# A graph attention layer on one core: hi and lo halves of the values in one product, bias rows added by DMA, every engine's order rewritten

## The diff under test

The high and low halves of the values lie side by side in one tile (32 high, two extra columns, 32 low). For seven heads one matmul of 66 columns makes p_hi·v_hi and p_hi·v_lo into separate columns of `mixed`; the eighth head keeps three matmuls, since 8 times 66 columns of f32 do not fit in the bank. VectorE scales the low columns in place (`scale_lower`) and adds them to `attended` (`add_lower`); the bank is free after that. The rows bo and bf2 are no longer held in SBUF: a DMA started by GpSimd reads the row from DRAM for all partitions and accumulates into the hidden state, 16 such DMAs for each row. Low parts change engines: all of the normalised inputs' and of the attended values' now on GpSimd, and three of every eight of the hidden layer's (f = 1, 5, 7) on VectorE. The orders of all five lists are new.

```diff
-    VW = HD + 2
+    VW = 2 * HD + 2
+    WIDE = H - 1
...
-        v = sb("v_hi", [P, U, H, VW], F16), sb("v_lo", [P, U, H, VW], F16)
+        v = sb("v", [P, U, H, VW], F16)
...
             def add_bias(k, u):
                 h = hid[:, bass.ds(u * U, U), :]
-                row = (bo_row, bf2_row)[k]
-                pool.tensor_tensor(h, h, row[:, :].unsqueeze(1).to_broadcast([P, U, D]), ALU.add)\
-                    .then_inc(bias_added[k], 1)
+                b = (bo, bf2)[k]
+                pool.dma_start(h, b.rearrange("(a c n) -> a c n", a=1, c=1).to_broadcast([P, U, D]), accum_op=ALU.add)\
+                    .then_inc(bias_added[k], 16)
...
             def mix_values(u, j):
                 s = j % 2
-                v_hi, v_lo = v
                 for n in range(H):
                     cols, h = chunk(n), head_of(n)
-                    accumulate(mixed[:, h * VW:h * VW + HD + 1],
-                               [(p_hi[s][:, cols], v_hi[:, j, h, 0:HD + 1]), (p_hi[s][:, cols], v_lo[:, j, h, 0:HD + 1]),
-                                (p_lo[s][:, cols], v_hi[:, j, h, 0:HD + 1])])
+                    at, values = h * VW, v[:, j, h, :]
+                    if h < WIDE:
+                        pe.matmul(mixed[:, at:at + VW], p_hi[s][:, cols], values, start=True, stop=False,
+                                  skip_group_check=True)
+                    else:
+                        pe.matmul(mixed[:, at:at + HD + 2], p_hi[s][:, cols], values[:, 0:HD + 2], start=True, stop=False,
+                                  skip_group_check=True)
+                        pe.matmul(mixed[:, at:at + HD], p_hi[s][:, cols], values[:, HD + 2:VW], start=False, stop=False,
+                                  skip_group_check=True)
+                    pe.matmul(mixed[:, at:at + HD + 1], p_lo[s][:, cols], values[:, 0:HD + 1], start=False, stop=True,
+                              skip_group_check=True)
...
+            lower = mixed[:, 0:WIDE * VW].rearrange("p (h d) -> p h d", d=VW)[:, :, HD + 2:VW]
+
+            def scale_lower(u, j):
+                dve.tensor_tensor(lower, lower, recip[:, 0:WIDE].unsqueeze(2).to_broadcast([P, WIDE, HD]), ALU.mult)                    .then_inc(lower_scaled, 1)
+
+            def add_lower(u, j):
+                h = att[:, j, 0:WIDE * HD].rearrange("p (h d) -> p h d", d=HD)
+                dve.tensor_tensor(h, lower, h, ALU.add).then_inc(att_summed, 1)
```

More of the change, by code:

```diff
@@ L750, in opening @@
-                pool.wait_ge(h_hi_ready, 32)
-                h_lo_part(3, 7)
-            def iteration(i):
+                pool.wait_ge(norm_hi_ready[1], 5)
+                norm_lo(1, 3, 0)
+                pool.wait_ge(norm_hi_ready[1], 6)
+                norm_lo(1, 3, 1)
+            def iteration(i):
+                pool.wait_ge(p_hi_ready, i * 4 - 22)
+                p_lo_part(i - 6, 1)
+                pool.wait_ge(val_hi, i * 2 - 10)
+                val_lo_part(i - 6, 1)
+                p_lo_part(i - 6, 2)
+                pool.wait_ge(moments[0], i - 2)
+                inv_std(0, i - 3)
+                pool.wait_ge(norm_hi_ready[0], i * 2 - 9)
+                norm_lo(0, i - 4, 0)
+                pool.wait_ge(h_hi_ready, i * 8 - 55)
+                h_lo_part(i - 7, 0)
+                pool.wait_ge(p_hi_ready, i * 4 - 20)
+                p_lo_part(i - 6, 3)
+                att_lo(i - 6, 0)
+                pool.wait_ge(h_hi_ready, i * 8 - 53)
+                h_lo_part(i - 7, 2)
+                pool.wait_ge(h_hi_ready, i * 8 - 52)
+                h_lo_part(i - 7, 3)
+                pool.wait_ge(h_hi_ready, i * 8 - 51)
+                h_lo_part(i - 7, 4)
+                pool.wait_ge(att_T_hi, i * 2 - 10)
+                pool.wait_ge(aT_ready[1], i * 32 - 176)
+                att_lo(i - 6, 1)
+                pool.wait_ge(h_hi_ready, i * 8 - 49)
+                h_lo_part(i - 7, 6)
+                norm_lo(0, i - 4, 1)
+                add_bias(1, i - 7)
+                pool.wait_ge(bias_added[0], i * 16 - 80)
+                add_bias(0, i - 5)
+                pool.wait_ge(val_hi, i * 2 - 9)
@@ L788, in iteration @@
-                pool.wait_ge(h_hi_ready, i * 8 - 40)
-                h_lo_part(i - 6, 7)
-            def closing():
+                pool.wait_ge(norm_hi_ready[1], i * 2 - 13)
+                norm_lo(1, i - 6, 0)
+                pool.wait_ge(norm_hi_ready[1], i * 2 - 12)
+                norm_lo(1, i - 6, 1)
+            def closing():
+                pool.wait_ge(p_hi_ready, 42)
+                p_lo_part(10, 1)
+                pool.wait_ge(p_hi_ready, 43)
+                p_lo_part(10, 2)
+                pool.wait_ge(val_hi, 22)
+                val_lo_part(10, 1)
+                pool.wait_ge(moments[0], 14)
+                inv_std(0, 13)
+                pool.wait_ge(bias_added[0], 176)
+                add_bias(0, 11)
+                norm_lo(0, 12, 0)
+                pool.wait_ge(p_hi_ready, 44)
+                p_lo_part(10, 3)
+                h_lo_part(9, 0)
+                pool.wait_ge(att_T_hi, 21)
+                att_lo(10, 0)
+                norm_lo(0, 12, 1)
+                h_lo_part(9, 2)
+                pool.wait_ge(h_hi_ready, 76)
+                h_lo_part(9, 3)
+                pool.wait_ge(att_T_hi, 22)
+                pool.wait_ge(aT_ready[1], 336)
+                att_lo(10, 1)
+                add_bias(1, 9)
+                h_lo_part(9, 4)
+                pool.wait_ge(h_hi_ready, 79)
+                h_lo_part(9, 6)
+                pool.wait_ge(val_hi, 23)
+                val_lo_part(11, 0)
@@ L1181, in opening @@
+                gelu(0, 1, flex[1])
+                act.wait_ge(ff1_done, 3)
+                gelu(0, 2, flex[0])
+                h_hi_part(0, 0)
+                act.wait_ge(att_summed, 6)
+                att_hi(1, 0)
+                act.wait_ge(gelu_done, 2)
+                h_hi_part(0, 1)
+                adj_weight(2, flex[2])
+                act.wait_ge(ff1_done, 4)
+                gelu(0, 3, flex[1])
                 act.wait_ge(shift_T, 5)
                 rows_of_shift(2, 0)
-                gelu(0, 2, flex[1])
@@ L1184, in opening @@
[L1184 to L1189 removed]
+                h_hi_part(0, 2)
+                act.wait_ge(h_lo_pool, 1)
+                gelu(0, 4, flex[0])
+                act.wait_ge(gelu_done, 4)
+                h_hi_part(0, 3)
+                act.wait_ge(gelu_done, 5)
+                h_hi_part(0, 4)
+                act.wait_ge(h_lo_ready, 1)
@@ new lines, in opening @@
+                act.wait_ge(ff1_done, 6)
+                gelu(0, 5, flex[2])
+                act.wait_ge(gelu_done, 6)
+                h_hi_part(0, 5)
+                act.wait_ge(ff1_done, 7)
+                act.wait_ge(h_lo_pool, 2)
+                gelu(0, 6, flex[1])
+                act.wait_ge(att_summed, 8)
+                act.wait_ge(aT_ready[0], 48)
+                att_hi(1, 1)
+                act.wait_ge(gelu_done, 7)
+                h_hi_part(0, 6)
+                act.wait_ge(ff1_done, 8)
@@ L1406, in iteration @@
-            def iteration(i):
+            def iteration(i):
+                act.wait_ge(shift_T, i * 2 - 10)
+                rows_of_shift(i - 6, 1)
+                act.wait_ge(norm_lo_pool[0], i * 2 - 10)
+                normalise(0, i - 4, 1)
+                act.wait_ge(offset_ready[1], i - 6)
+                normalise(1, i - 7, 0)
+                act.wait_ge(logit_moved, i * 4 - 21)
+                exp_of(i - 6, 2)
+                act.wait_ge(normed[1], i * 2 - 13)
+                norm_hi(1, i - 7, 0)
+                normalise(1, i - 7, 1)
+                act.wait_ge(normed[1], i * 2 - 12)
+                norm_hi(1, i - 7, 1)
@@ L1514, in closing @@
                 exp_of(10, 3)
                 table_of(ACT.Gelu)
-                act.wait_ge(qk, 47)
-                qk_hi_part(11, 2, flex[1])
+                act.wait_ge(qk, 48)
+                qk_hi_part(11, 3, flex[1])
+                act.wait_ge(ff1_done, 73)
+                gelu(9, 0, flex[0])
+                norm_hi(0, 12, 1)
+                act.wait_ge(ff1_done, 74)
+                gelu(9, 1, flex[2])
+                act.wait_ge(gelu_done, 73)
+                h_hi_part(9, 0)
@@ new lines, in closing @@
+                h_hi_part(9, 2)
+                att_hi(10, 0)
+                act.wait_ge(ff1_done, 76)
+                gelu(9, 3, flex[2])
+                rows_of_shift(11, 0)
+                act.wait_ge(gelu_done, 76)
+                h_hi_part(9, 3)
+                act.wait_ge(ff1_done, 77)
+                act.wait_ge(h_lo_pool, 46)
+                gelu(9, 4, flex[1])
+                act.wait_ge(gelu_done, 77)
+                h_hi_part(9, 4)
+                act.wait_ge(h_lo_ready, 28)
@@ L1613, in closing @@
                 gelu(10, 2, flex[2])
+                act.wait_ge(qk, 52)
+                qk_hi_part(12, 3, flex[1])
+                act.wait_ge(p_ready, 48)
+                p_hi_part(11, 3)
```

(180 more changed lines are left out.)

3337 lines of the change are left out of this document (1632 added, 1705 removed).

## What the kernel has to compute

```python
normed = layernorm(hidden, g1, b1)
q, k, v = normed @ Wq + bq, normed @ Wk + bk, normed @ Wv + bv      # split into heads
logits = einsum('bhnd,bhmd->bhnm', q, k) / sqrt(32) + (2*adj - 1)
weights = softmax(logits) * (0.25 + 0.75*adj)
weights = weights / maximum(weights.sum(-1), 1e-6)
attended = einsum('bhnm,bhmd->bhnd', weights, v)                    # heads joined again
hidden = hidden + attended @ Wo + bo
h2 = layernorm(hidden, g2, b2)
out = hidden + gelu(h2 @ Wf1 + bf1) @ Wf2 + bf2
```

## The kernel as it stood

| what | value |
|---|---|
| time, median of 3 | 665.84 us |
| profiled execution, its own time | 668.27 us |
| its span | 666.5 us |
| PE busy | 633.8 us (95%) |
| ACT busy | 530.5 us (80%) |
| POOL busy | 516.8 us (78%) |
| DVE busy | 498.1 us (75%) |
| mean busy share of DMA engines in the slices of the span | 0 to 8 tenths, mostly 2 to 4 |
| PE in the chain that ended last | 49% |

### Its profile

The page is one execution under the profiler, slowest core; times in us unless marked ns, Lnnn a source line. Parts: engine busy times, 40 slices in busy tenths (PEclk is TensorE's granted clock), DMA queues, the critical chain, the costliest instruction groups (busy, mean ns, idle before and its releaser), DMA issues.

```text
span 666.5 us, 19894 instructions
## 1 busy us (share of the span) xinstructions
PE 633.8 (95%) x8228; PEld 443.7 (67%) x8228; DVE 498.1 (75%) x878; ACT 530.5 (80%) x841; POOL 516.8 (78%) x424
## 2 busy tenths in 40 slices
PE   5887799999999999999999999899999999999997
PEld 4654467576767758576776858576676767668655
DVE  5888897687888878788878888678787767767310
ACT  5677789788898889889898888888896798778661
POOL 2476689979888797988879797785978966786943
PEclk9987899999999999999999999999999999999999
DMA  8515042233342432323243333336502324311230
GB/s 214 173 50 112 1 81 65 62 84 95 91 64 73 95 77 50 79 75 75 71 94 79 73 68 79 56 73 81 97 18 48 65 48 84 55 41 33 64 95 32
DMA packets 129340, 49.52 MB, mean 74 GB/s; under 512 B 102016, under 2 KB 129024, under 8 KB 129280
## 3 DMA queue, kind: packets, MB, share of 16 engines
q1 hardware_dynamic: 128464, 47.87, 33.6%
q10 hardware_dynamic: 816, 0.79, 0.4%
HBM read 16.13 MB, written 8.39 MB: 37 GB/s over the span
## 4 chain that ended last, share of the span: by engine, by line
PE 49%; POOL 23%; issue 11%; ACT 8%; DMA 4%; DVE 3%; SPq 2%; POOLq 0%; DVEq 0%; ACTq 0%
PE flex L2028 27%; PE flex L2146 12%; POOL h_lo L580 7%; POOL p_lo L568 5%; PE mixed L2028 3%; POOL rstd L549 3%; POOL v_lo L563 2%; POOL minus_mean L546 2%; ACT nrm L1002 2%; PE logit L2106 2%; DMA nT_lo<-n_lo 2%; POOL hid L558 1%; POOL var_eps L547 1%; DMA aT_lo<-a_lo 1%; PE mixed L2016 1%
## 5 line engine op out<-in xcount | busy, mean ns | idle before, releaser
L568 POOL TENSOR_TENSOR p_lo<-p,p_hi 128x1024 f16<-128x1024 f32 x64 | 139.0, 2173 | 68.4 <-ACT p_hi L1037 68.2
L580 POOL TENSOR_TENSOR h_lo<-h,h_hi 128x512 f16<-128x512 f32 x128 | 147.8, 1174 | 39.2 <-ACT h_hi L1047 35.4
L2146 PE MATMUL flex<-wf_hi,h_hi 128*128 128x256 f16 x512 | 139.7, 273 | 1.2 <-ACT h L1043 0.8
L2146 PE MATMUL flex<-wf_hi,h_lo 128*128 128x256 f16 x512 | 139.5, 273 | 0.0
L2146 PE MATMUL flex<-wf_lo,h_hi 128*128 128x256 f16 x512 | 139.5, 273 | 0.0
L1043 ACT ACTIVATE h<-flex,bias_folded 128x512 f32<-128x512 f32 x128 | 87.5, 686 | 38.1 <-PE flex L2028 30.7
L2028 PE MATMUL flex<-nT_hi,wf_hi 128*128 128x512 f16 x256 | 97.2, 380 | 4.0 <-DMA nT_lo<-n_lo 3.6
L2028 PE MATMUL flex<-nT_hi,wf_lo 128*128 128x512 f16 x256 | 97.0, 379 | 0.0
L2028 PE MATMUL flex<-nT_lo,wf_hi 128*128 128x512 f16 x256 | 97.0, 379 | 0.0
L3043 DVE TENSOR_TENSOR p<-e,weight 128x1024 f32<-128x1024 f32 x64 | 84.2, 1331 | 3.7 <-ACT e L1034 3.6
L3038 DVE TENSOR_TENSOR e<-logit,adjT 128x1024 f32<-128x1024 f32 x64 | 76.6, 1214 | 9.8 <-PE logit L2106 9.2
(11 more groups left out here) (123 smaller groups left out, 1619.9 us busy)
## 6 DMA issues: line engine op xcount, KB each, us to landing
hid<-in_x SPq DMA_DIRECT2D x16, 512.0 KB, 4.0
out<-hid SPq DMA_DIRECT2D x32, 256.0 KB, 2.3
adj_sb<-in_adj SPq DMA_DIRECT2D x16, 256.0 KB, 3.0
h_hi<-in_L_gnn_Wf SPq DMA_DIRECT2D x1, 1024.0 KB, 8.9
h_lo<-in_L_gnn_Wf SPq DMA_DIRECT2D x1, 1024.0 KB, 11.2
aT_hi<-a_hi SPq DMA_TRANSPOSE x32, 2.4
aT_lo<-a_lo SPq DMA_TRANSPOSE x32, 2.4
nT_lo<-n_lo SPq DMA_TRANSPOSE x30, 3.1
```

Of the source, the lines that this page charges most:

```text
L568: pool.tensor_tensor(p_lo[s][:, :], p32[s][:, :], p_hi[s][:, :], ALU.subtract).then_inc(p_lo_ready, 1)
L580: pool.tensor_tensor(h_lo[:, f, :], h32[:, f % 4, :], h_hi[:, f, :], ALU.subtract).then_inc(h_lo_pool, 1)
L2146: mm = pe.matmul(dst[:, jj * D:(jj + 1) * D], lhs, rhs, start=(f == 0 and n == 0), stop=(f == FC - 1 and n == 2))
```

## Forecast, written ahead of the run

TensorE was taken to bound the kernel, busy for all of an 80 us middle stretch. Most of the 9.9 us saved on matmuls, a microsecond or two either way, gave 656 us, 8 times in 10 between 649 and 666.

## On the chip

Slower: a run takes 11.5% more time than it did.

The changed kernel takes 742.82 us (median of 4 runs, 738.39 to 747.26), the kernel before 666.06 us in the same comparison: a ratio of 1.115 (95% interval 1.108 to 1.122), 76.8 us slower. The profiled execution took 744.32 us, its span is 742.5 us.

A forecast was written before the change was run, and what follows sets the result against it.

The forecast's parts named there:

- The step that failed: For the accumulating DMAs of the bias rows: they meet DMA engines busy a third of the time; no time was given.
- The rival: Fuller VectorE, later bank release and late bias sums make TensorE wait 0.3 us per graph, 19 us: 675 us; slower 0.18.
- The term for the matmuls: On TensorE, the narrow matmuls of one graph take 446 ns instead of 600: 0.154 us saved, 9.9 us over 64 graphs.
- A microsecond or two either way from the new orders: Allowance for the new orders of the lists, around most of the 9.9 us saved.
- What VectorE and GpSimd pay: VectorE: two more passes, about 51 us, some 6 per 80 us stretch, within 12.8 spare; GpSimd loses 40.5 us, gets lighter.

## Afterwards

### Why the prediction was wrong

**What was forecast.** 656 us: the matmuls saved would come off the end, because TensorE was busy for all of the middle, and the other engines and the DMAs had room.

**The main cause of the outcome** is the accumulating DMAs that add the bias rows. The changed kernel without them, and without any other addition of the rows, took 667.5 us instead of 742.8: they cost 75.3 us, and the whole loss is 76.8. Put alone into the kernel before, with its orders and its matmuls, they made 744.5 us out of 666.4. Most of it is not the accumulation: with plain copies of the same bytes in their place the changed kernel still took 729.8 us.

**The step that failed** is the sentence that these DMAs meet DMA engines that are busy a third of the time. It took the DMAs as a matter of bandwidth and put no term for them into the sum. What the runs showed in its place is the time from issue to landing, and what stands behind it: a DMA of a bias row lands 10.0 (bf2) or 11.6 us (bo) after its issue at the median. In the loop the last step of a unit waits for it, the store waits for that step, and SyncE's list, which is issued in its order, has the transposes of a later unit behind that store. One DMA issued at 284.13 us was so followed by the products from these transposes at 301.07; TensorE had other work until 298.3 and stood idle for 2.8 us. And most transposes that are issued while such a DMA is in flight land only after it: 28 of 32 in the changed kernel, with a median of 5.7 us against 3.1 for those that met none. TensorE's matmuls waited 28.8 and 16.9 us for the two kinds of low-part transposes, 4.9 and 0.8 in the kernel before. Against the changed kernel without the DMAs, the five units of the loop from unit 5 to unit 10 (counted from 0) lost 15.4 us, the work before them 29.5 and the work behind them 30.2; how much each of the two ways took is not separated. The page of before showed that TensorE's products from `nT` and `aT` hang on transposes through the same DMA engines; how long a DMA from GpSimd's queue takes it did not show.

**The clock took a share.** TensorE's mean granted clock was 0.949 of full speed in the changed kernel and 0.982 without the DMAs, for the same 7780 matmuls. In the changed kernel's trace it fell ten times after 95 us to its lower level (0.5 of full speed, 1.2 GHz), for 44 us in all, each time during a wait of TensorE of 1.7 to 5.9 us or within 1.1 us of its end; four other waits of 1.8 to 2.8 us were followed by no fall. Without the DMAs it stayed at full speed from 85 us to the end. The matmuls were busy for 648.2 us instead of 626.8. So of the 75.1 us between these two profiled spans (742.5 and 667.4), 21.4 are busy time and 53.7 (94.3 less 40.6) idle time.

**The rival named the kind of harm but not its size.** Late bias sums were in its sentence, at 0.3 us for each of 64 graphs, 19 us together with the late bank. The DMAs cost four times that: their late landing does not delay one step alone, but also the transposes behind it in SyncE's list and those in flight beside it. The bank's later release, the other half of the rival, hardly counted: TensorE's matmuls waited 4.0 us for it in all, 0.7 in the kernel before.

**The term for the matmuls was nearly right.** Forecast were 0.154 us a graph, 9.9 us in all; measured 0.46 instead of 0.60 us, 9.0 us in all. In the loop it shows: with the value halves alone in the old order a unit took 37.6 us instead of 38.1. It did not reach the end. With the halves alone the kernel took 666.6 us; without the bias additions the changed kernel gained 11.0 us between unit 2 and unit 15 and reached unit 2 10.0 us later. "A microsecond or two either way from the new orders" was the second miss: without the bias additions the opening alone, in its new order, cost as much as the matmuls had to give; why is open.

**What VectorE and GpSimd pay came out much as forecast.** The two new passes are busy for 25.3 and 24.5 us, forecast 51; VectorE rose from 498.1 to 532.0 us in all and was not what TensorE mainly waited for. GpSimd fell from 516.8 to 487.8, of which starting the 32 DMAs took 46.3 us (24.7 for bo, 21.6 for bf2), a cost that the prediction left out.

### What to carry to other kernels

Price a DMA that replaces a pass of an engine by its time from issue to landing and by who stands behind it, in the list that waits and among the transfers in flight, and not by its share of the bandwidth. Here a long transfer put just ahead of short ones that TensorE lives on held most of them until it had landed: look for what the lists issue in the next ten microseconds. Where a store has to wait for the end of a long chain, whatever stands behind it in the same list waits too.

### What the runs showed of the hardware that was not expected

- A DMA of 512 KB from GpSimd's queue took 8.8 to 11.6 us at the median to land, with or without accumulation, while a load of as many bytes from SyncE's queue took 4.2 to 4.7. From q0's share of the changed kernel's page, 19.5% of 742.5 us over 32 DMAs, each kept the 16 engines busy for 4.5 us on average: less than half of its time. What fills the rest was not tried and is open. Nor is it shown that the queue makes the difference: the bias DMAs read one row of 1 KB for all partitions, the load reads 512 KB of its own. Where bf2's DMA was issued 0.8 to 0.9 us ahead of bo's in the loop, bo's took 11.8 to 13.0 us; with bf2 added on GpSimd instead, 9.0 to 9.1. The Trainium skill, page "DMA: Bandwidth & Descriptors", section "Anatomy of one DMA — SWDGE (gpsimd) path", has a fit of 2.0 us and the bytes at 436 GB/s, by which 512 KB would be an estimated 3.2 us; the DMAs of the bias rows took about three times that, and the measurement decides.
- Transposes from SyncE's queue were held beside such a DMA although it left the DMA engines idle for about half of the time: in one case the transposes' queue moved 11 packets in 5 us in which the other kept the engines busy for 52.3%, then 544 in 3 us as the other ended. In the changed kernel 28 of the 32 transposes issued while a bias DMA was in flight landed only after it. What holds them was not tried.
- A pass of GpSimd over the hidden state held back VectorE's passes between SBUF tiles until it ended (3.37 us at the median for the passes `p` that met one, 1.22 for those that met no pass of GpSimd), and not the one that reads PSUM alone (2.28 us either way). Moving 32 such passes back into the changed kernel's order, which was not made for them, cost 29.5 us (697.0 against 667.5).
